# A gated cross-attention block with experts: exponents turned through DRAM, squares on ScalarE, indicators turned in the tail

## The chip, the cores and the metric

The kernel runs on one core of one Trainium2 chip. The metric is the device time of one execution in microseconds; the kernel before has a median of 922.94 us in 3 runs (922.24 to 925.48).

## The reference

There are B = 16 batches of S = 256 tokens with D = 512 features. What is computed, cut to what matters:

```python
x = x + tanh(g_xattn) * softmax(layernorm(x) @ Wq @ (ctx @ Wk).T / sqrt(D)) @ (ctx @ Wv)
n = layernorm(x)                                   # the second norm
probs = softmax(n @ gate_w + gate_b, axis=1)       # over the 256 tokens of a batch, 8 experts
vals, idx = top_k(probs, 2)
y = relu(relu(relu(n @ w1 + b1) @ w2 + b2) @ w3 + b3)   # of each expert
v[e] = sum over all tokens of y[e] * (vals of the token, if e is among its two)
x = x + tanh(g_ffn) * (ind @ v)                    # ind: 1 for the two chosen experts
```

All is float32 at the interface. Large products are made in three matmuls of a rounded type (high x high, high x low, low x high), so each operand is split into a high part, which ScalarE copies, and a low part, which VectorE or GpSimd subtracts.

## The kernel before, in words

The kernel has an attention part over the batches, an expert part over tiles of 352 token slots, and a tail that adds the experts' sums to the rows and stores them. Each engine has its own queue and its own order, written out by hand: a function `batch(b, parity)` for each engine lists what the engine does while batch b is in its middle, and `pipeline` runs it for b = -1 to 2 as single code, for b = 3 to 12 as a loop of five rounds of two, and for b = 13 and 14 as single code; batch 15 is written out behind it, mixed with the first expert tiles. Semaphores join the queues. In the loop the argument is a register, so `late(m)` and `by_dve(m)` are true there.

**TensorE** in batch b: the scores of b into PSUM bank 0 (`scores`), the values (`values`, context times Wv) into banks 3 and 4, the gate logits of b-2 (`gate_logits`, L1553 to L1557), the four transposes of b's exponents (`pt_transposes`, L1512, back into bank 0), A times x of b+1 (`x_times_a`; A is Wq Wk^T), the transposed gate probabilities of b-2 (L1574), and P times V of b (`p_times_v`) with the ranks of b-2 in its middle (`ranks`: L1501 and L1502 count tokens of each expert, L1504 twice turns the indicators of 128 tokens into rows by expert, three copies of them, 24 rows). For batches 12 to 15 it also transposes the rows of the second norm (L1443).

**VectorE** in batch b: the maximum of the scores and the bias of the exponent (`exp_bias`, L1015, L1019), the low parts of the gate rows (L1047), of x and of V, the first norm's statistics of b+1 (L999, L1004), the gate softmax of b-2, the low part of P, the best two of 8 experts (`two_best`, L1131 to L1142), the slots of the pairs (`slots`, L1057 to L1076, the first of which copies the turned indicators from PSUM into `ind24`), and then `attended`: the residual add (L1118), the block transposes of the gate rows of b-1 (L1042, 32x32 blocks) and the second norm's statistics of b.

**ScalarE**: the exponents with their sums (L756), the normalised rows of b-1 (L822), and the high parts. **GpSimd**: the small arithmetic of both norms (L639 to L658), the low part of the context (L662), and four indirect stores of the pairs (L672). **SyncE** issues all other transfers in order: context of b+1 (L464), x of b+3 (L472), the store of the normalised rows of b-1 (L450), x transposed of b+2 (L480), and the gate rows of b-1 read back from DRAM in four parts (L458) so that 32x32 block transposes finish a full transpose.

In **the tail** 32 matmuls (L1776) multiply `ind24` with the experts' sums over eight PSUM banks in turn; VectorE adds 26 of the results to the rows (L1419), ScalarE and GpSimd six, and SyncE stores them by batch (L613).

Of the kernel before, what the change touches and what calls it, by code (L numbers as in the profile page):

```python
# [103 lines left out]

def by_pe(m):

    return isinstance(m, int) and GATE_BLOCKS <= m < B
# [15 lines left out]
def flamingo_block(nc, x, x_t, ctx_t, g_xattn, g_ffn, wq_t, wk_t, wv, gate_w, gate_b,  # L123
# [10 lines left out]
    rows_dram = nc.dram_tensor("rows_dram", (TILE, D), F32).ap()  # L134
    w_dram = [w1, w2, w3]
# [3 lines left out]
    with ExitStack() as ctx:  # L139
# [33 lines left out]
        ind24 = alloc(ctx, "ind24", [3 * E, TOK], BF16)  # L173
# [14 lines left out]
        with ExitStack() as ph:  # L188
# [22 lines left out]
            alloc(ph, "experts_own_room", [P, EXPERTS_OWN // 4 - TH * D - S // QB * P - DC * S], F32)  # L211
# [13 lines left out]
            rn2 = alloc(ph, "rn2", [P, 4, RC], F32)  # L225
            mhalf = alloc(ph, "mhalf", [P, RC], F32)
# [16 lines left out]
            ind3 = alloc(ph, "ind3", [P, RC, 3, E], BF16)  # L243
# [51 lines left out]
        with ExitStack() as ph:  # L295
            vs_rest = alloc(ph, "vs_rest", [P, DC, E], F32)
            v3 = alloc(ph, "v3", [P, DC, 3, E], BF16)
            v_rows = alloc(ph, "v_rows", [P, 2, D], F32)
            v24 = alloc(ph, "v24", [3 * E, D], BF16)

# [27 lines left out]
        R_IND = bR[0:3 * E, 0:S]  # L328
# [51 lines left out]
        h_los = [sem(f"h_los{n}") for n in range(2)]  # L380
        bn_step, gate_step = sem("bn_step"), sem("gate_step")
# [3 lines left out]
        last_done = sem("last_done")  # L385
        o_done, out_sent = sem("o_done"), sem("out_sent")
# [10 lines left out]
        def sends_by_end(n):  # L397
            return sum(1 for m in range(B) if buf(m, m % 2) == n)

# [30 lines left out]
        def _(sp):  # L430
# [21 lines left out]

            def load_gate_rows(m):
                need(sp, xn2_out, 16 * (m + 1))
                need(sp, gt_ready, m)
                for q in range(NQ):
                    rows = xn2_dram[bass.ds(m * S, S), q * P:(q + 1) * P].rearrange("(g b) d -> b g d", b=QB)
                    sp.dma_start(gate_rows[q * QB:(q + 1) * QB], rows).then_inc(gate_rows_in, 16)  # L458

            def batch(b, parity):  # L460
# [6 lines left out]
                if exists(b + 3, B):  # L467
                    need(sp, x_in, (b + 3) * 16)
                    if isinstance(b, int) and b + 3 == 2:
                        sp.wait_ge(a_mm, DC)  # L470
                        sp.wait_ge(s_wv_lo, 1)
                    sp.dma_start(x_all[:, bass.ds(b + 3, 1)], x_v[bass.ds(b + 3, 1)].rearrange("a p c d -> p a c d")  # L472
                                 ).then_inc(x_in, 16)

# [143 lines left out]
        def _(pool):  # L618
# [40 lines left out]

            def context_low(m):  # L660
                need(pool, c_his, m + 1)
                pool.tensor_tensor(c_lo[:], c_raw[:], c_hi[:].bitcast(F32), ALU.subtract).then_inc(c_los, 1)  # L662
# [12 lines left out]
            def batch(b, parity):  # L675
                if isinstance(b, int) and b == BATCHES[0]:
                    context_low(0)
                    norm1_scale(0)
                elif exists(b + 1, B):
                    norm1_scale(b + 1)  # L680
                    context_low(b + 1)
                if isinstance(b, int) and b == KNOWN + 2:
                    gather(0)
                if exists(b - 2, B):
                    send_pairs(b - 2, parity)
                if exists(b, B):
                    norm2_scale(b)
# [62 lines left out]
        def _(act):  # L750
            def exp(m):

                need(act, nbias_ready, 2 * (m + 1))
                need(act, tp_done, m)
# [19 lines left out]

            def pt_high(m):
                need(act, tp_done, m + 1)
# [39 lines left out]
            def norm2(m):  # L816
# [3 lines left out]
                need(act, xn2_out, 16 * m)  # L820
                for c in range(RC):
# [3 lines left out]

            def batch(b, parity):
                if by_dve(b - 2):
                    gt_high_late(b - 2)
                if exists(b, B):
                    exp(b)  # L830
                if exists(b - 1, B):
# [132 lines left out]

            act.wait_ge(vt_done, 1)
            act.activation(v24[:, D // 2:], bank[1][0:3 * E, 0:D // 2], ACT.Copy).then_inc(v24_ready, 1)
            for n in filter(by_pool, range(B * RC)):
                act.wait_ge(o_done, n + 1)
                need(act, res_pool, pool_rows(n) - 1)
                act.activation(v_rows[:, (n // 4) % 2], bank[n % 8][:], ACT.Copy).then_inc(res_copied, 1)  # L970
# [3 lines left out]
        def _(dve):  # L974
# [63 lines left out]

            def gate_blocks(m):
# [14 lines left out]
            def slots(m, parity):  # L1054
                k = buf(m, parity)
                dve.wait_ge(rank_done, m + 1)
                dve.tensor_copy(ind24[:, bass.ds(m * S, S)], R_IND).then_inc(slot_step, 1)  # L1057
# [49 lines left out]

            def attended(m):
# [17 lines left out]
            def two_best(m):  # L1126
# [7 lines left out]
                for c in range(RC):  # L1134
# [7 lines left out]
                dve.tensor_tensor(ind3[:], oh[:, :, 0].unsqueeze(2).broadcast_to([P, RC, 3, E]),  # L1142
                                  oh[:, :, 1].unsqueeze(2).broadcast_to([P, RC, 3, E]), ALU.add).then_inc(top_step, 1)

            def batch(b, parity):
                if exists(b, B):
                    exp_bias(b)
                if in_time(b - 2) and b - 2 > LATE_GATE:
# [31 lines left out]
                if exists(b, B):  # L1180
# [68 lines left out]
            def bn_before(m, first_norm):  # L1249

                if first_norm:
                    seconds = m - 1 if not isinstance(m, int) else max(0, m - 1)
                    return RC * (m + seconds)
                firsts = m + 2 if not isinstance(m, int) else min(B, m + 2)
                return RC * (m + firsts)
# [159 lines left out]
            for n in range(B * RC):  # L1415
                if not by_pool(n):
                    dve.wait_ge(o_done, n + 1)
                    row = x_all[:, n // RC, n % RC]
                    dve.tensor_tensor(row, bank[n % 8][:], row, ALU.add).then_inc(res_dve, 1)  # L1419
# [3 lines left out]
        def _(pe):  # L1423
# [54 lines left out]
            def values(m, c):  # L1478
# [3 lines left out]
                need(pe, x2_done, 2 * m)  # L1482
                split_product(bV[c][:], cols(c_hi, c_lo, c * P, P), cols(wv_hi, wv_lo, 0, D), v_done)
# [13 lines left out]
            def ranks(m):  # L1497

                need(pe, top_step, NTOP * (m + 1))
                ind = ind3[:, :, 0]  # L1500
                pe.matmul(R_RANK, tri_half[:], ind, start=True, stop=True)  # L1501
                pe.matmul(R_TOT, ones_half[:], ind, start=True, stop=True)  # L1502
# [3 lines left out]
                last.then_inc(rank_done, 1)  # L1506
# [38 lines left out]
            def gate_logits(m):  # L1545

                if isinstance(m, int) and m == 0:
                    pe.wait_ge(s_gw_lo, 1)
                need(pe, gt_los, 2 * (m + 1))
                need(pe, slot_step, NSTEP * (m - 1) + 4)  # L1550


                pe.matmul(bR[0:GLO + E, 0:S], gw[:, 0], gt_hi[:, 0], start=True, stop=False)  # L1553
                for i in range(DC):
                    pe.matmul(R_LOGIT, gw[:, i, 0:E], gt_lo[:, i], start=False, stop=False)  # L1555
                for i in range(1, DC):
                    last = pe.matmul(bR[0:GLO + E, 0:S], gw[:, i], gt_hi[:, i], start=False, stop=(i == DC - 1))  # L1557
                last.then_inc(gate_done, 1)
# [18 lines left out]
            def batch(b, parity):  # L1577
# [14 lines left out]
                if exists(b, B):  # L1592
# [170 lines left out]

            pe.wait_ge(v_step, 1 + 4)
# [5 lines left out]
            for n in range(B * RC):  # L1770

                if n >= 8 and by_pool(n - 8):
                    pe.wait_ge(res_copied, pool_rows(n - 7))
                elif n >= 8:
                    pe.wait_ge(res_dve, dve_rows(n - 7))
                pe.matmul(bank[n % 8][:], ind24[:, n * P:(n + 1) * P], v24[:], start=True, stop=True  # L1776
# [44 lines left out]
```

## Time and profile before

| | us |
|---|---|
| median of 3 runs | 922.94 |
| profiled execution | 923.53 |
| its span | 921.8 |
| TensorE busy | 904.5 (98%) |
| VectorE busy | 715.9 (78%) |
| ScalarE busy | 502.3 (54%) |
| GpSimd busy | 285.0 (31%) |

An engine's busy time is the union of its instructions; the rest of the span it waits or issues. The profile gives a matmul's start as recorded, its end as modelled, so the step from one start to the next tells what a matmul holds. The chain that ended last lies on TensorE for 92% of the span, on VectorE for 4%. The attention part takes the first 346 us or so, the tail the last 28.

### The profile page before, as it was taken

Reading aid. Unit: us, or ns where it says so; the run is one execution under the profiler, and the core shown is the slowest. Engines: PE = TensorE matmul, PEld = TensorE weight load, DVE = VectorE, ACT = ScalarE, POOL = GpSimd, SP = SyncE. Lnnn points to the kernel's source line nnn. Section 1 sums busy time; section 2 is a strip of 40 time slices with the busy share of each in tenths; the row PEclk is TensorE's granted clock in tenths of the full one; section 3 lists DMA queues with packets and bytes.
Section 4 is the critical chain, followed back from the end, with each engine's and each line's share of the span. In section 5 each row is a group of like instructions: output and inputs, shape, how many; then the busy total and the mean of one; then the engine's idle time right before and its main releaser. Section 6 shows DMA issues by size and latency. Waiting matters only on the chain.

```text
span 921.8 us, 18677 instructions
## 1 busy us (share of the span) xinstructions
PE 904.5 (98%) x5650; PEld 850.4 (92%) x5650; DVE 715.9 (78%) x1305; ACT 502.3 (54%) x695; POOL 285.0 (31%) x314
## 2 busy tenths in 40 slices
PE   9999999999999999999999999999999999999985
PEld 6989888888888889999999999999999999999981
DVE  6668888888888787867777777777777777777756
ACT  5354544455444477646666666666666666666521
POOL 4234545655455648721111111111111111110003
PEclk9999999999999999999999999999999999999995
DMA  7434443334432555377757888953753753752009
GB/s 240 161 117 141 155 158 116 114 127 162 157 102 70 141 128 141 98 181 215 194 178 192 243 249 240 250 167 109 190 166 110 193 163 110 192 165 57 17 17 364
DMA packets 105412, 144.95 MB, mean 157 GB/s; under 512 B 29729, under 2 KB 70433, under 8 KB 102177
## 3 DMA queue, kind: packets, MB, share of 16 engines
q1 hardware_dynamic: 97952, 127.15, 45.8%
q0 software_dynamic: 7424, 17.38, 7.1%
q8 instruction: 17, 0.28, 0.1%
q14 instruction: 19, 0.15, 0.1%
HBM read 112.95 MB, written 31.53 MB: 157 GB/s over the span
## 4 chain that ended last, share of the span: by engine, by line
PE 92%; DVE 4%; POOL 1%; issue 1%; ACT 1%; DMA 0%; DVEq 0%; SPq 0%; POOLq 0%; ACTq 0%
PE bank L1429 29%; PE bank L1431 28%; PE bank L1430 28%; DVE x_all L1419 2%; POOL slot_pair L672 1%; PE bank L1555 1%; PE bank L1512 1%; PE bank L1557 1%; PE bank L1574 1%; PE bank L1711 0%; DMA wk_raw<-in_wk_t 0%; PE bank L1443 0%; PE bank L1463 0%; PE bank L1464 0%; PE bank L1504 0%
## 5 line engine op out<-in xcount | busy, mean ns | idle before, releaser
L1429 PE MATMUL bank<-h_hi,w_hi 128*128 128x352 f32 x744 | 241.3, 324 | 0.0
L1431 PE MATMUL bank<-h_hi,w_lo 128*128 128x352 f32 x744 | 240.1, 323 | 0.0
L1430 PE MATMUL bank<-h_lo,w_hi 128*128 128x352 f32 x744 | 239.0, 321 | 0.0
L702 POOL DMA_INDIRECT xg<-xn_dram,idx x72 | 85.2, 1183 | 366.6 <-DMA idx<-slot_pair 351.5
L1007 DVE TENSOR_TENSOR w_lo<-w_raw,w_hi 128x2048 fp32r<-128x2048 f32 (+1 forms) x74 | 165.8, 2240 | 23.9 <-ACT w_hi L879 17.9
L896 ACT ACTIVATE h<-bank,bias 128x352 f32<-128x352 f32 x192 | 96.0, 552 | 138.6 <-PE bank L1431 111.2
L879 ACT ACTIVATE w_hi<-w_raw 128x2048 fp32r<-128x2048 f32 x71 | 135.5, 1908 | 36.8 <-PE bank L1431 32.4
L1007 DVE TENSOR_TENSOR h_lo<-h,h_hi 128x704 fp32r<-128x704 f32 x88 | 78.1, 888 | 84.0 <-ACT h_hi L902 84.0
L1429 PEld LDWEIGHTS bank<-h_hi,w_hi 128*128 128x128 f32 x744 | 139.8, 188 | 0.1
L1430 PEld LDWEIGHTS bank<-h_lo,w_hi 128*128 128x128 f32 x744 | 139.7, 188 | 0.0
L1431 PEld LDWEIGHTS bank<-h_hi,w_lo 128*128 128x128 f32 x744 | 139.3, 187 | 0.0
L1429 PE MATMUL bank<-et_hi,w_hi 128*128 128x352 f32 x376 | 121.4, 323 | 0.0
L1430 PE MATMUL bank<-et_lo,w_hi 128*128 128x352 f32 x376 | 120.4, 320 | 0.0
L1431 PE MATMUL bank<-et_hi,w_lo 128*128 128x352 f32 x376 | 120.4, 320 | 0.0
L672 POOL DMA_INDIRECT slot_pair<-pair,slot_u x64 | 68.4, 1069 | 72.3 <-DVE pair L1076 50.9
L902 ACT ACTIVATE h_hi<-h 128x704 fp32r<-128x704 f32 x96 | 76.2, 794 | 4.4 <-PE bank L1557 0.6
L1430 PEld LDWEIGHTS bank<-et_lo,w_hi 128*128 128x128 f32 x376 | 70.7, 188 | 0.0
L1429 PEld LDWEIGHTS bank<-et_hi,w_hi 128*128 128x128 f32 x376 | 70.5, 187 | 0.0
L1431 PEld LDWEIGHTS bank<-et_hi,w_lo 128*128 128x128 f32 x376 | 70.4, 187 | 0.0
L1429 PE MATMUL bank<-xt_hi,a_hi 128*128 128x256 f32 x240 | 69.1, 288 | 0.0
L1430 PE MATMUL bank<-xt_lo,a_hi 128*128 128x256 f32 x240 | 67.9, 283 | 0.0
L1431 PE MATMUL bank<-xt_hi,a_lo 128*128 128x256 f32 x240 | 67.8, 283 | 0.0
(221 smaller groups left out, 1744.0 us busy)
## 6 DMA issues: line engine op xcount, KB each, us to landing
w_raw<-in_w SPq DMA_DIRECT2D x24, 1024.0 KB
xq<-rows_dram SPq DMA_DIRECT2D x80, 176.0 KB
w_raw<-in_w SPq DMA_DIRECT2D x48, 256.0 KB
rows_dram<-xg SPq DMA_DIRECT2D x20, 512.0 KB, 3.3
wb<-slot_pair SPq DMA_DIRECT2D x24, 352.0 KB
xt_raw<-in_x_t SPq DMA_DIRECT2D x16, 512.0 KB, 3.8
c_raw<-in_ctx_t SPq DMA_DIRECT2D x16, 512.0 KB, 4.1
x_all<-in_x SPq DMA_DIRECT2D x16, 512.0 KB
```

What stands on the lines that cost most here:

```text
L672: pool.indirect_dma_start(slot_pair, bass.IndirectOffsetOnAxis(ap=slot_u[:, k, n:n + 1], axis=0), pair[:, k, n], None).then_inc(pair_sent[ ...
L702: pool.indirect_dma_start(xg[0:n, c], None, rows, bass.IndirectOffsetOnAxis(ap=idx[0:n, c, 0:1], axis=0)).then_inc(gathered, 16)
L879: act.activation(w_hi[n][:], w_raw[n][:], ACT.Copy).then_inc(w_his[n], 1)
L896: act.activation(h[:, oc], layer_banks(n, m)[oc][:, 0:TILE], ACT.Relu, bias=bias[n][:, oc:oc + 1]).then_inc(relu_done[n], 1)
L902: act.activation(h_hi[n][:, 2 * k:2 * k + 2], h[:, 2 * k:2 * k + 2], ACT.Copy).then_inc(h_his[n], 1)
L1007: dve.tensor_tensor(dst, src, hi.bitcast(F32), ALU.subtract).then_inc(done, 1)
L1419: dve.tensor_tensor(row, bank[n % 8][:], row, ALU.add).then_inc(res_dve, 1)
L1429: pe.matmul(out_ap, lh, rh, start=(i == 0), stop=False)
L1430: pe.matmul(out_ap, lh, rl, start=False, stop=False)
L1431: last = pe.matmul(out_ap, ll, rh, start=False, stop=(i == n - 1))
L1512: last = pe.transpose(bS[:, k * S + c * P:k * S + (c + 1) * P], pexp[:, c, k * P:(k + 1) * P], ident[:])
L1555: pe.matmul(R_LOGIT, gw[:, i, 0:E], gt_lo[:, i], start=False, stop=False)
```

## The change

The exponents of the loop's batches (3 to 12) are no longer transposed by TensorE. SyncE writes them to DRAM in runs of 64 floats and reads them back in another order (`turn_p`), and VectorE finishes with 32x32 block transposes (`p_blocks`). The keys of a batch then stand in another order, and the values are made in that order too (weights of every second column). For batches 2 to 12 the second norm's mean comes as an accumulator of the residual add, and its variance from squares summed by ScalarE (`squares`). The indicators stay by rows in `ind_all` and are turned by TensorE in the tail, two batches at a time (`turn_indicators`), and copied by ScalarE; the tail's matmuls use six banks in place of eight. The orders of ScalarE and VectorE in the loop are written anew (`loop_batch`), with the block transposes of the gate rows two batches back, the slots between the two residual adds, and `values` waiting for each half of the residual by itself. The gate's matmuls begin with the high parts before the wait for the low ones.

```diff
+p_dram = nc.dram_tensor("p_dram", (RC * NQ, P, QB * RC), F32).ap()
...
 # SyncE, batch(b), behind the load of x of b+3
+def turn_p(m):
+    for c in range(RC):
+        sp.wait_ge(exp_done, RC * m + c + 1)
+        sp.dma_start(p_dram[c * NQ:(c + 1) * NQ].rearrange("q p d -> p q d"),
+                     pexp[:, c].rearrange("p (q d) -> p q d", q=NQ)).then_inc(p_out, 16)
+    sp.wait_ge(p_out, 16 * RC * (m - PT_FIRST + 1))
+    sp.wait_ge(pt_los, m)
+    sp.dma_start(p_rows[:], p_dram.rearrange("(c q) (b g) d -> (q b) c (g d)", c=RC, b=QB)).then_inc(p_in, 16)
...
 # GpSimd
+def norm2_mean(m):
+    pool.wait_ge(x2_done, RC * (m + 1))
+    pool.tensor_scalar(mean2[:], sum2[:], -1.0 / D, None, ALU.mult).then_inc(ln2_mean, 1)
+def norm2_scale_of_squares(m):      # first in batch(m + 1)
+    pool.wait_ge(ln2_stat, RC * (m + 1))
+    pool.tensor_scalar(rn2[:, 0, :], square2[:], 1.0 / D, EPS, ALU.mult, ALU.add).then_inc(ln2_small, 1)
+    pool.tensor_tensor(rn2[:, 1, :], rn2[:, 0, :], mhalf[:], ALU.pow).then_inc(ln2_small, 1)
+    pool.tensor_tensor(rn2[:, 3, :], mean2[:], rn2[:, 1, :], ALU.mult).then_inc(ln2_small, 2)
...
 # ScalarE
+def pt_high_of_blocks(m):
+    act.wait_ge(pv_done, RC * m)
+    act.wait_ge(pt_ready, RC * (m - PT_FIRST + 1))
+    act.activation(pt_hi[:], pt_raw[:], ACT.Copy).then_inc(pt_his, 1)
+def squares(m):
+    act.wait_ge(ln2_mean, m - PT_FIRST + 2)
+    for c in range(RC):
+        act.activation(unread[:, c], x_all[:, bass.ds(m, 1), c].rearrange("p a d -> p (a d)"), ACT.Square,
+                       bias=mean2[:, c:c + 1], accum_out=square2[:, c:c + 1]).then_inc(ln2_stat, 1)
+def loop_batch(b):
+    exp(b); gt_high_late(b - 2); squares(b - 1); v_high(b); gate_low(b - 2); norm2(b - 1)
+    gate_exp(b - 2); pt_high_of_blocks(b); context_high(b + 1); qa_high(b + 1); xt_high(b + 2)
...
 # VectorE
+def p_blocks(m):
+    dve.wait_ge(p_in, 16 * (m - PT_FIRST + 1))
+    dve.wait_ge(pt_his, m)
+    for c in range(RC):
+        dve.transpose(pt_raw[:, :, c * P:(c + 1) * P].rearrange("p k (b g) -> p g k b", b=QB),
+                      p_rows[:, c].rearrange("p (g i k) -> p g k i", i=QB, k=RC)).then_inc(pt_ready, 1)
+def loop_batch(b, parity):
+    exp_bias(b); gate_blocks(b - 2); xt_low(b + 1); gt_low_late(b - 2); norm1_stats(b + 1)
+    v_low(b); gate_maximum(b - 2); p_blocks(b); gate_scale(b - 2); pt_low_of_blocks(b)
+    two_best(b - 2); qa_low(b + 1); residual(b, lambda: slots(b - 2, parity))
...
 # TensorE
-for c in range(RC):                 # end of ranks(m)
-    last = pe.matmul(bR[0:3 * E, c * P:(c + 1) * P], ind3[:, c].rearrange("p r e -> p (r e)"),
-                     ident_half[:], start=True, stop=True)
...
-if exists(b, B):
+if exists(b, B) and not by_blocks(b):
     pt_transposes(b)
...
+def turn_indicators(k):             # 0 and 1 ahead of the wait for the sums, then at n % 4 == 2
+    if k >= 2:
+        pe.wait_ge(ind24_done, k - 1)
+    for i in range(2 * RC):
+        rows = ind_all[:, 2 * k + i // RC, i % RC].rearrange("p r e -> p (r e)")
+        last = pe.matmul(turn_banks[k % 2][0:3 * E, i * P:(i + 1) * P], rows, ident_half[:], start=True, stop=True)
+    last.then_inc(turned, 1)
```

## Rows read from the trace of the kernel before

**Rows 1.** Stretch, us; PE, PEld, DVE, ACT, POOL busy; clock, DMA share, GB/s.

```profile
158.00:177.50 19.50, 19.50 (x129) 17.08 (x129) 16.65 (x44) 9.34 (x17) 10.74 (x14) 1.00 0.41 133
```

**Rows 2.** TensorE in time, one batch: start us, us, engine, line, operation.

```profile
155.91 0.28 PE L1429 MATMUL bank<-c_hi,qa_hi 128*128 128x256 f32 x1
...
164.28 0.31 PE L1553 MATMUL bank<-gt_hi,gw 128*40 128x256 f32 x1
...
165.25 0.60 PE L1512 MATMUL bank<-ident,pexp 128*128 128x128 f32 x4
165.60 0.36 PE L1429 MATMUL bank<-xt_hi,a_hi 128*128 128x256 f32 x1
...
171.52 0.40 PE L1574 MATMUL bank<-ident,probs 8*128 8x8 f32 x2
...
173.50 0.17 PE L1502 MATMUL bank<-ind,ones_half 128*128 128x16 bf16 x1
173.60 0.28 PE L1504 MATMUL bank<-ident_half,ind 128*24 128x128 bf16 x2
173.81 0.50 PE L1429 MATMUL bank<-v_hi,pt_hi 128*128 128x512 f32 x1
...
175.31 0.28 PE L1429 MATMUL bank<-c_hi,qa_hi 128*128 128x256 f32 x1
```

**Rows 3.** The chain of waits, one batch: start us, us in the chain, what.

```profile
87.75 0.44 PE bank L1512 x4
```

**Rows 4.** VectorE in time, the same batch.

```profile
158.02 2.03 DVE L1042 STREAM_TRANSPOSE gt_raw<-gate_rows 128x1024 f32<-128x1024 f32 x1
...
161.89 0.69 DVE L1015 TENSOR_REDUCE smax<-bank 128x2 f32<-128x512 f32 x1 [0.28 <-issue]
...
162.91 1.23 DVE L1047 TENSOR_TENSOR gt_lo<-gt_raw,gt_hi 128x1024 fp32r<-128x1024 f32 x1
...
165.19 1.28 DVE L999 BATCH_NORM_STATS2 st<-x_all 128x6 f32 x2
...
167.57 1.29 DVE L1007 TENSOR_TENSOR v_lo<-bank,v_hi 128x512 fp32r<-128x512 f32 x2 [0.70 <-ACT v_hi L768]
...
172.07 0.24 DVE L1131 MAX8 top<-bank 128x8 f32<-128x8 f32 x2 [0.21 <-PE bank L1574]
...
173.20 0.21 DVE L1142 TENSOR_TENSOR ind<-oh 128x48 bf16<-128x48 f32 x1
```

**Rows 5.** ScalarE in time, the same batch.

```profile
162.91 0.56 ACT L756 ACTIVATE pexp<-bank,nbias,rn 128x256 f32<-128x256 f32 x1 [1.71 <-DVE nbias L1019]
...
163.92 0.20 ACT L756 ACTIVATION_READ_ACCUMULATOR pexp<-bank,nbias,rn 128x1 f32 x1
165.53 1.52 ACT L822 ACTIVATE xn<-x_all,rn 128x512 f32 x2 [1.42 <-POOL rn L658]
```

**Rows 6.** GpSimd in time, the same batch.

```profile
164.31 1.02 POOL L658 TENSOR_TENSOR rn<-rn 128x2 f32<-128x2 f32 x1
...
170.17 2.40 POOL L662 TENSOR_TENSOR c_lo<-c_raw,c_hi 128x1024 fp32r<-128x1024 f32 x1 [1.30 <-ACT c_hi L773]
```

**Rows 7.** Gate rows load, line 458: from issue to landing.

```profile
DMA to landing us min/median/max: 2.4/2.7/3.1
```

**Rows 8.** Stretches of 1 us: short rows, then large rows.

```profile
173.00:174.00 1.00, 1.00 (x8) 0.48 (x7) 0.97 (x3) 0.24 (x1) 0.00 (x0) 1.00 0.88 198
...
168.00:169.00 1.00, 1.00 (x10) 1.00 (x10) 1.00 (x3) 0.95 (x3) 0.60 (x3) 1.00 0.95 389
```

**Rows 9.** The tail: TensorE in time, then a stretch.

```profile
896.65 0.39 PE L1766 MATMUL bank<-ident_half,v 128*24 128x128 bf16 x4 [2.64 <-DVE v L1410]
...
897.50:913.60 16.10, 13.62 (x32) 4.01 (x32) 15.62 (x26) 3.59 (x6) 7.68 (x6) 0.51 0.84 339
```

**Rows 10.** TensorE in time, transposes of the second norm, batch 13.

```profile
282.68 1.23 PE L1443 MATMUL bank<-ident,xn 128*128 128x128 f32 x8 [0.93 <-ACT xn L822]
```

**Rows 11.** ScalarE in time, the first instruction.

```profile
0.78 1.28 ACT L859 ACT_TABLE_LOAD   x1 [0.78 <-PEq L1812]
```

More of the change, by code:

```diff
@@ L753, in exp @@
                 need(act, nbias_ready, 2 * (m + 1))
-                need(act, tp_done, m)
+                if not by_blocks(m):
+                    need(act, tp_done, turned_by_pe(m))
+                need(act, pt_his, m)
                 for c in range(RC):
@@ L1106, in gate_scale, with residual @@
                 dve.tensor_scalar(probs[:], R_LOGIT, gsum[:, 1:2], None, ALU.mult).then_inc(probs_ready, 1)
+            def residual(m, between=None):
+                dve.wait_ge(exp_done, RC * (m + 1))
+                dve.reciprocal(rsum[:], ssum[:]).then_inc(coef_ready, 1)
+                dve.wait_ge(coef_ready, 2 * m + 1)
+                dve.tensor_scalar(coef[:], rsum[:], tg_attn[:, 0:1], None, ALU.mult).then_inc(coef_ready, 1)
+                dve.wait_ge(coef_ready, 2 * m + 2)
+                dve.wait_ge(ln2_small, 4 * m)
+                wait_alone(dve, "dve")
+                for c in range(RC):
+                    if c == 1 and between is not None:
+                        between()
+                    row = x_all[:, bass.ds(m, 1), c].rearrange("p a d -> p (a d)")
+                    dve.wait_ge(pv_done, 2 * m + c + 1)
+                    dve.scalar_tensor_tensor(out=row, in0=bV[c][:], scalar=coef[:, c:c + 1], in1=row,
+                                             op0=ALU.mult, op1=ALU.add, accum_out=sum2[:, c:c + 1]).then_inc(x2_done, 1)
             def attended(m):
@@ L1481, in values @@
                     pe.wait_ge(c_los, 1)
-                need(pe, x2_done, 2 * m)
-                split_product(bV[c][:], cols(c_hi, c_lo, c * P, P), cols(wv_hi, wv_lo, 0, D), v_done)
+                if not isinstance(m, int) or m > 0:
+                    need(pe, x2_done, RC * (m - 1) + c + 1)
+                if by_blocks(m):
+                    keys = ([t[:, i, c::RC] for i in range(DC)] for t in (c_hi, c_lo))
+                else:
+                    keys = cols(c_hi, c_lo, c * P, P)
+                split_product(bV[c][:], tuple(keys), cols(wv_hi, wv_lo, 0, D), v_done)
             def values_with_ranks(m, c, ranked):
@@ L1761, in _ @@
             tile_pipeline(pe, tile, tiles_in_use(pe))
+            def turn_indicators(k):
[3 more added lines that the diff above has]
+                    rows = ind_all[:, 2 * k + i // RC, i % RC].rearrange("p r e -> p (r e)")
+                    out = turn_banks[k % 2][0:3 * E, i * P:(i + 1) * P]
+                    last = pe.matmul(out, rows, ident_half[:], start=True, stop=True)
+                last.then_inc(turned, 1)
+            pe.wait_ge(slot_step, NSTEP * B)
+            turn_indicators(0)
+            turn_indicators(1)
             pe.wait_ge(v_step, 1 + 4)
```

157 lines of the change are left out of this document (123 added, 34 removed).

## The prediction

> **What bounds the kernel now.** I read the table of busy shares first, then the stretches, then single engines in time. One batch of the attention part takes about 19.4 us: its score products begin at 155.91 and the next batch's at 175.31 [rows 2]. In a window of 19.5 us TensorE is busy for all of it, at the granted clock 1.00 (full, 2.4 GHz), while VectorE has 16.65 us, ScalarE 9.34 and GpSimd 10.74 [rows 1]. The reader is to see in the timeline of TensorE that each start follows the one before at the pitch of the products, with nothing between. So an instruction taken from TensorE in this part shortens the run by what it held the queue, as long as the other engines keep their dates; an instruction moved to ScalarE or VectorE costs nothing until a date is missed. The chain that ended last gives the same: the four transposes of the exponents stand in it with 0.44 us a batch [rows 3].
>
> **The sum is made on the profiled execution**, 923.53 us (span 921.8). It is 0.6 us above the median of the runs, 922.94.
>
> **1. Four transposes of the exponents, batches 3 to 12.** Removed: 0.44 us each batch [rows 3]. The timeline shows the same hold: they begin at 165.25, the products after them at 165.60, and these open with a matmul of 0.36 instead of 0.28 us [rows 2]. Bounds 0.35 and 0.44; ten batches at 0.44 give **-4.4 us**.
>
> **2. Two of the four small matmuls of the ranks, all 16 batches.** The pair that transposes the indicators begins at 173.60 and the next product at 173.81, 0.21 us [rows 2]. Some of that is the turn to the next product, which stays: the step before the pair is 0.10 (173.50 to 173.60). Bounds 0.11 and 0.21; I take 0.15, in the middle: 16 x 0.15 = **-2.4 us** (-1.8 to -3.4). The product ahead of the ranks often ends before the indicators are there; that wait stays, since it hangs on the transposed probabilities of TensorE itself and the 1.3 us of VectorE behind them.
>
> **3. The same 32 transposes in the tail.** The first two groups of four stand ahead of TensorE's wait for the expert sums, 2.64 us of idleness. The others are 24 matmuls and 6 copies by ScalarE. From 897.5 on the DMA engines are busy at 0.84 with 339 GB/s while VectorE adds for 15.62 of 16.10 us, and TensorE's matmuls run ahead of it at the clock 0.51 [rows 9]. Four more of 128 columns per four output rows stay under what the stores take for these. So 0, bounds 0 and +1.
>
> **4. The order of the gate's matmuls** (high parts first, then the wait for the low ones) removes nothing: the eight take 0.97 us, 164.28 to 165.25, back to back. 0.
>
> **5. The new dates inside a batch**, from the start of its scores (155.91 is 0); the durations without a group of their own are of steps of 0.2 to 0.8 us in the same timelines. TensorE without 1 and 2 comes to the gate at 8.4 (164.28), to A times x at 9.3, to the transposed probabilities at 15.1 (171.52 less 0.44), to P times V at 15.5 and to the next scores at 18.8.
> VectorE: today its maximum starts at 6.0 (161.89) because the block transposes (2.03) and the second norm's statistics stand ahead [rows 4]. With these gone it can start when the scores end, 3.1; the bias is there at 4.1. Then block transposes 2.03, two subtractions (162.91 to 165.19, 2.28), first norm 1.7, low part of V 1.3 and gate maximum 0.8: it reaches the new transposes of P at 12.15. These move 512 elements; 1024 take 2.03 [rows 4], so 1.05 (bounds 1.0 and, as their writes are strided, 2.1).
> ScalarE: both exponents take 1.21 (162.91 to 164.12), so they end at 5.4 [rows 5]. High part of the gate rows to 7.3. The squares are two passes over 512 elements; two normalising passes take 1.52 [rows 5], with the accumulator reads (0.20) 1.75, to 9.0. High part of V to 10.1. GpSimd's three small operations (0.26, 0.72, 1.02, with waits 2.4; the last of the old four [rows 6]) give the scale at 11.5, the normalising ends at 13.1, the gate's exponent at 13.6, P's high part at 14.2; VectorE's low part at 15.0, **0.45 us before TensorE asks at 15.5**.
> Behind: the best two after the transposed probabilities take 1.34 (172.07 to 173.41, rows 4), both subtractions of the next query 1.3, so 18.4 against 18.8. Context high part 15.2, GpSimd's low part 2.40 [rows 6], 17.7 against 18.8. The residual adds are 0.75 each with an accumulator read of some 0.14, the slots between them 1.3: 21.7, when the next scores end (21.8). Every date is met, the nearest by 0.1 to 0.4 us. I count 0 for all of it; the bounds are -1.0 (VectorE reaches the maximum earlier) and +0.5 a batch.
>
> **6. P through DRAM.** SyncE issues two writes (128 KB each) at 5.0 and 5.5, waits, and issues a read of 256 KB. The gate rows, 128 KB in runs of 512 bytes, land 2.4 to 3.1 us after their issue, 2.7 in the middle [rows 7]. I take 3.1 for the second write and 3.0 for the larger read: 5.5 + 3.1 = 8.6, and 11.6: before VectorE comes at 12.15. The date from which TensorE waits is 15.46 - 1.05 - 0.65 - 0.75 = 13.0. The round trip may take 7.6 us; I estimate 6.2, with bounds 4.9 (twice the shortest landing) and 9.3 (a write at twice the longest, a read at the longest). The writes are in runs of 256 bytes, which the trace of before has nowhere. In the stretch of gate rows (runs of 512 bytes) 198 GB/s stand beside a share of 0.88, against 389 GB/s at 0.95 for large rows [rows 8]; halved again, 256 KB take 2.3 us instead of 1.2, of which about half lies before the last issue: +0.5, still in time. Behind P in SyncE's queue stand the store of the normalised rows (ready at 13.1, when P's issues are long over) and then the gate rows: 13.2 and two landings of 3.1, with 2 us for four issues, make 21.4, used at 22.9.
> The Trainium skill (DMA: Bandwidth & Descriptors, Specifications) says that transfers need 512 bytes for line rate and are read, modified and written below it. It speaks against this change; were the data's 1.2 us to cost twice its time for it, the round trip would be an estimated 7.4 us and still 0.2 inside. The trace shows the lower rate of short runs, not a step at 512.
>
> **7. The weights of V's products** are read at a stride of two elements. The transposes that read every fourth one last 1.23 us for eight, at most 0.15 each [rows 10]; a product of 512 columns holds TensorE 0.25 (six in 1.50, 173.81 to 175.31). The load hides. 0.
>
> **Sum:** 923.53 - 4.4 - 2.4 = 916.7, less the 0.2 to 0.6 by which this execution is above the median: **916.4**. Bounds of 1 and 2 (-5.3 to -7.8), of 3 and of small stalls give 914.5 to 918.3 as this case's own range.
>
> **Rivals.**
> (a) *P comes late.* Place: VectorE's wait for the read, ahead of gate scale, low part of P and so TensorE at 15.5. Each us beyond 7.6 is paid ten times. For: 256-byte runs are untested here, and the context and x loads (1 MB) are issued shortly before. Against: by the dates above they go out right behind the gate rows, at 18.5 and 19.2, and P's first write of the next batch at 23.8. At 8.3 us the gain is gone, from 8.8 on it is slower by over 0.5%; at 9.0 us it is 10 x 1.4 - 6.8 = +7.2, **930 us**.
> (b) *The tight dates give most back.* 0.1 to 0.4 us of slack with some twenty semaphore waits in the chain of 5: 0.4 us a batch lost leaves -2.8, **920.5 us**. For: squares, scale and normalising now stand in one row ahead of P's high part. Against: each duration is from a row and ScalarE gains 2 us at the exponent.
> (c) *Squares need another function table.* One table load is seen, 1.28 us [rows 11], ahead of exponent, tanh, relu and copies alike. If Square is not in it, two loads a batch, 2.6 us, fall into ScalarE's chain with 0.45 of slack: 10 x 2.1 - 6.8 = +14, **938 us**.
> For this the Trainium skill (ScalarE: Activation LUTs, Table sets) says that cheap functions stand in every set, and does not name Square among them; a switch of sets costs 2.66 us by the same page, which would give an estimated 965 us. The trace's single load agrees with the rule for relu and copy.
> (d) *More gain.* Today the product before the ranks waits in every second batch; a VectorE that is early frees that: another -1.5, **913.5 us**.
>
> **Chances.** Forecast 0.62, (d) 0.05, (b) and mild (a) 0.18, (a) 0.11, (c) and weights that are slow at a stride 0.04. A measurement here tells about 0.5% (4.6 us) from no change. Faster by more (under 918.3): 0.67; within: 0.18; slower: 0.15. The range 913.5 to 924 holds the forecast, most of (d) and the better part of (b).
>
> **What would show it.** In the changed profile: scores every 18.8 us in batches 3 to 12; no line of exponent transposes there; the ranks' step to the next product under 0.2; ScalarE's first exponent about 4.2 after the scores; P's read landed before 12.2; one table load. Wrong would be a TensorE idle before P times V or before the scores that names VectorE's low part, or VectorE waiting for the read of P; a VectorE that waits for TensorE between the final adds would refute step 3.

## The result and the profile after

The changed kernel takes 941.32 us (median of 4 runs, 940.29 to 942.58) against 922.97 of the kernel before: ratio 1.0185, 95% interval 1.0166 to 1.0204. It is slower; the forecast was 916.4 us, with a range up to 924. The profiled execution took 942.33 us with a span of 940.4.

Where the span grew is read from TensorE's starts in the two traces (start of a batch's scores to the next ones); the tail is counted from VectorE's first add:

| stretch, us | before | after | difference |
|---|---|---|---|
| batches 3 to 12 (the loop) | 193.56 | 207.15 | +13.59 |
| batch 13 | 21.43 | 22.70 | +1.27 |
| batch 14 and all before batch 3 | 99.78 | 99.45 | -0.33 |
| scores of batch 15 to the first add of the tail | 583.21 | 584.80 | +1.59 |
| tail | 23.78 | 26.31 | +2.53 |

The loop by windows, first after, then before (stretch; PE, PEld, DVE, ACT, POOL busy; clock, DMA share, GB/s):

```profile
78.15:285.30 207.15, 189.26 (x1202) 166.68 (x1200) 172.53 (x426) 108.70 (x210) 96.30 (x130) 0.99 0.53 149
```

```profile
78.30:271.86 193.56, 193.37 (x1262) 170.40 (x1260) 165.57 (x430) 93.35 (x170) 104.47 (x130) 1.00 0.41 133
```

TensorE has less work and is no longer always busy: 18 us of the loop it waits. The waits name for whom (after; engine, line, whom: us in total, times, longest):

```profile
ACT pt_hi L857 <- DVE pt_raw L1166: 17.5, 10, 5.0
PEld bank L1678 <- DVE ind L1295: 15.7, 14, 1.7
DVE pt_raw L1166 <- DMA p_rows<-p_dram: 14.8, 10, 4.7
...
PE bank L1678 <- DVE ind L1295: 10.0, 9, 1.3
```

So two things are late: P's read in DRAM, and the indicators on which the ranks hang.

**P late.** SyncE's queue in batch 6, whose scores start at 140.71 (after; start us, us), and the landing of all ten reads:

```profile
145.49 0.93 SPq L500 DMA_DIRECT2D p_dram<-pexp  x2
149.83 0.36 SPq L505 DMA_DIRECT2D p_rows<-p_dram  x1
```

```profile
DMA to landing us min/median/max: 3.5/4.3/7.7
```

The writes go out at 4.8 and 5.3 us after the scores (forecast 5.0 and 5.5); the read goes out only at 9.1 and in this batch needs 7.7 us. It landed 12.4 to 16.8 us after the scores, against a turning date of 13.0. P times V is forecast at 15.5 and starts at 15.56 wherever P is in time; its delays in the ten batches are 1.49, 0, 1.01, 3.86, 0.98, 1.07, 0, 0, 0, 0, together 8.4 us.

What else is in flight: GpSimd's four indirect DMAs, which send the pairs of the ranks. First the same batch of the changed kernel, then one of the kernel before whose scores start at 155.91 (the first and the last of the four, and what they wait for):

```profile
144.08 0.21 POOL L721 TENSOR_SCALAR mean<-sum 128x2 f32<-128x2 f32 x1 [5.19 <-DVE x_all L1258]
144.91 1.07 POOL L745 DMA_INDIRECT slot_pair<-pair,slot_u  x1 [0.63 <-issue]
...
149.06 1.10 POOL L745 DMA_INDIRECT slot_pair<-pair,slot_u  x1 [0.30 <-issue]
```

```profile
157.15 1.08 POOL L672 DMA_INDIRECT slot_pair<-pair,slot_u  x1 [4.22 <-DVE pair L1076]
...
161.06 0.96 POOL L672 DMA_INDIRECT slot_pair<-pair,slot_u  x1 [0.30 <-issue]
```

Before, they ran from 1.2 to 6.1 us after the scores. The change moved them to 4.2 to 9.5, because the mean of the second norm now stands ahead of them and waits for the residual add. So they lie beside P's writes and the issue of P's read.

**Indicators late.** VectorE, then GpSimd, in the same batch (after):

```profile
159.39 0.69 DVE L1130 TENSOR_TENSOR pt_lo<-pt_raw,pt_hi 128x512 fp32r<-128x512 f32 x1 [0.23 <-ACT pt_hi L857]
...
160.47 0.17 DVE L1288 FIND_INDEX8 topi<-top,bank 128x8 uint32<-128x8 f32 x1
...
160.61 0.16 DVE L1288 FIND_INDEX8 topi<-top,bank 128x8 uint32<-128x8 f32 x1
160.81 2.02 DVE L1290 TENSOR_TENSOR oh<-topi,iota_e 128x32 f32<-128x32 uint32 x1
162.86 0.17 DVE L1295 TENSOR_TENSOR ind<-oh 128x16 bf16<-128x16 f32 x1
```

```profile
160.38 2.39 POOL L735 TENSOR_TENSOR c_lo<-c_raw,c_hi 128x1024 fp32r<-128x1024 f32 x1 [6.98 <-ACT c_hi L852]
```

The one-hot comparison takes 0.19 us in the loop before; here it lasts until GpSimd's low part of the context ends (162.77). That low part waits for ScalarE's high part of the context, which stands behind P's high part: the later P is, the later it runs and the longer it holds the comparison. The first row of each group, over the loop (after, then before):

```profile
L1290 DVE TENSOR_TENSOR oh<-topi,iota_e x9: 1187/1737/2018, 96.2 to 262.6; 128x32 f32<-128x32 uint32 x9
```

```profile
L1137 DVE TENSOR_TENSOR oh<-topi,iota_e x9: 191/192/193, 95.5 to 250.3; 128x32 f32<-128x32 uint32 x9
```

From P times V to the ranks it is 1.49 us unhindered (1.50 in batches 13 and 14) and 2.5 to 3.0 here: 13.0 us in ten batches. A batch with neither wait would take 15.56 us to P times V, 1.49 to the ranks and 1.51 to the next scores, 18.56 in all (the shortest that any run shows is 18.57, in e5 and e9). Ten of these are 21.5 us less than the 207.15 measured, and the two waits make 21.4 of it. The Trainium skill (SBUF — State Buffer, Who interferes with whom) says that a VectorE instruction with two SBUF inputs contends with a GpSimd instruction that reads SBUF, and that the later one waits for the whole of the other. The trace agrees: the comparison is held to 0.1 us of the other's end, while the searches of indices ahead of it, at 160.47 and 160.61 with their data in PSUM, take their usual 0.17.

**The clock in one batch.** TensorE stood for 3.30 us before the probabilities of batch 6. Windows: the wait, the products after it, the ones after the ranks:

```profile
156.00:159.30 3.30, 0.01 (x1) 0.02 (x1) 1.55 (x4) 0.57 (x2) 0.00 (x0) 1.00 0.54 199
...
160.10:163.10 3.00, 2.94 (x7) 1.83 (x7) 2.78 (x9) 2.32 (x4) 2.39 (x1) 0.50 0.62 168
163.10:164.60 1.50, 1.50 (x8) 1.27 (x9) 1.46 (x4) 0.00 (x0) 0.00 (x0) 0.95 0.42 109
```

At 0.50 (1.2 GHz) a product of 512 columns takes 0.43 instead of 0.23 us. Here that is hidden, since the ranks wait for the indicators anyway.

**The tail.** TensorE in time, a window with the tail's clock, then the chain that ended last (after):

```profile
914.20 0.60 PE L1943 MATMUL bank<-ident_half,ind_all 128*24 128x128 bf16 x4
914.74 1.88 PE L1964 MATMUL bank<-v,ind 24*128 24x512 bf16 x4
916.55 0.60 PE L1943 MATMUL bank<-ident_half,ind_all 128*24 128x128 bf16 x4
```

```profile
914.20:929.00 14.80, 14.80 (x51) 4.90 (x51) 13.62 (x22) 5.91 (x10) 4.61 (x4) 0.50 0.82 332
```

```profile
929.24 0.61 ACT v_rows L1093
929.85 0.07 issue
929.92 1.27 POOL x_all L823
931.19 0.40 issue
931.59 1.29 POOLq L170
```

Four rows take TensorE 2.35 us with the turns of the next ones, 1.81 of it for the rows alone, and the profile shows it busy all the time at the granted clock 0.50, so it doesn't wait for one of the six banks; before, GpSimd's rows, one in four, came every 1.71 us, with VectorE the one that was always busy [rows 9]. And the span now ends with GpSimd: its closing drain runs from 931.59 to 940.16, while the last store, issued at 933.18, landed at 938.1. Before, the drain (911.84 to 920.45) ended 0.9 us ahead of the last store.

### The profile page after: what moved, and what is told of

The parts are those of the page before. It is cut to its first block, busy times and chain, and to the rows that moved or that the text cites. A ratio compares the mean times of both kernels' runs of the same rounds, so it can differ in the third digit from the quotient of the medians.

```text
span 940.4 us, 18773 instructions
## 1 busy us (share of the span) xinstructions
PE 903.3 (96%) x5610; PEld 848.8 (90%) x5610; DVE 720.6 (77%) x1303; ACT 523.6 (56%) x747; POOL 277.1 (29%) x314
## 4 chain that ended last, share of the span: by engine, by line
PE 80%; DMA 6%; DVE 5%; issue 3%; POOL 2%; ACT 1%; SPq 1%; POOLq 0%; DVEq 0%; ACTq 0%
PE bank L1601 25%; PE bank L1603 25%; PE bank L1602 24%; DMA p_rows<-p_dram 3%; DMA p_dram<-pexp 2%; DVE oh L1290 2%; POOL slot_pair L745 1%; PE bank L1964 1%; DMA idx<-slot_pair 1%; ACT pexp L835 1%; PE bank L1615 0%; DVE topi L1288 0%; DMA wk_raw<-in_wk_t 0%; PE bank L1635 0%; DVE pt_raw L1166 0%
## 5 line engine op out<-in xcount | busy, mean ns | idle before, releaser
L779 POOL DMA_INDIRECT xg<-xn_dram,idx x72 | 87.3, 1212 | 364.8 <-DMA idx<-slot_pair 349.1
L745 POOL DMA_INDIRECT slot_pair<-pair,slot_u x64 | 74.9, 1171 | 32.1 <-issue 21.7
```

The costliest lines, as they stand in the source:

```text
L745: pool.indirect_dma_start(slot_pair, bass.IndirectOffsetOnAxis(ap=slot_u[:, k, n:n + 1], axis=0), pair[:, k, n], None).then_inc(pair_sent[ ...
L779: pool.indirect_dma_start(xg[0:n, c], None, rows, bass.IndirectOffsetOnAxis(ap=idx[0:n, c, 0:1], axis=0)).then_inc(gathered, 16)
```

## The experiments

"Loop" is batches 3 to 12, as above. The kernel before is in every comparison on the same chip, at 925.6 to 925.8 us there, so medians of the table are compared with that and not with 922.97. The last three columns come from the one execution that was profiled.

| kernel | median us | ratio, 95% interval | loop | batch 13 | tail |
|---|---|---|---|---|---|
| e1 context early | 940.06 | 1.0163 [1.0143, 1.0182] | 201.35 | 24.19 | 25.34 |
| e2 no trip | 927.40 | 1.0022 [1.0012, 1.0031] | 191.40 | 23.89 | 26.51 |
| e3 both | 923.52 | 0.9983 [0.9969, 0.9996] | 188.21 | 22.70 | 25.90 |
| e4 before, low part late | 932.22 | 1.0070 [1.0053, 1.0087] | 198.97 | 21.16 | 23.82 |
| e5 e1, sends moved | 926.27 | 1.0010 [0.9994, 1.0026] | 189.75 | 20.03 | 26.33 |
| e6 e1, long writes | 943.91 | 1.0194 [1.0177, 1.0210] | 207.21 | 24.21 | 26.17 |
| e7 indicators alone | 923.52 | 0.9976 [0.9966, 0.9986] | 189.89 | 20.77 | 25.87 |
| e8 e7, last row | 921.13 | 0.9961 [0.9948, 0.9974] | 190.00 | 20.78 | 24.30 |
| e9 e1, sends first | 937.23 | 1.0147 [1.0124, 1.0169] | 198.95 | 25.45 | 26.52 |
| e10 e9, last row | 935.79 | 1.0126 [1.0103, 1.0150] | 198.85 | 26.83 | 24.41 |

**Context early (e1).** The changed kernel, with ScalarE's high part of the context ahead of the second norm, so that GpSimd's low part runs before the one-hot comparison:

```diff
                 gate_low(b - 2)
+                context_high(b + 1)
                 norm2(b - 1)
                 gate_exp(b - 2)
                 pt_high_of_blocks(b)
-                context_high(b + 1)
```

> The changed kernel with one move: in ScalarE's loop order the high part of the next context stands before the second norm and no longer behind the high part of P. Same work, right output. Theory C (collision): in the changed kernel the product before the ranks waits 1.0 to 1.5 us in each of batches 3 to 12, because VectorE's comparison that makes the one-hot rows is held until GpSimd's low part of the context ends. Now that low part ends at about 15.2 us after the start of the scores, before the comparison at 16.6 or later, so the comparison takes 0.19 us and the ranks come 1.5 us behind P times V: 13 us less, 928 us. Rival L (lateness): the ranks wait because VectorE comes late from the wait for P; then the comparison stays at its place and less than 3 us are gained, 939 us or more.

The collision is gone (comparison 0.191 to 0.196 us, P times V to ranks 1.5 in most batches), but P landed later than in the changed kernel, 14.4 to 14.7 in five batches and 16.8 in batch 6 (the changed kernel has one at 14.5, three at 13.9 to 14.0 and 16.8). The total missed its expectation by 12 us and came out as its rival's did, though the collision is gone. The loop gained 5.8 of 13.0 us: P's delays grew from 8.4 to 12.9 us, and the slow clock took some 2.5 of its own in batch 6. Batch 13 took 1.5 us more. In batch 6 the clock now costs by itself (window after P times V began at 156.4):

```profile
156.40:159.00 2.60, 2.52 (x6) 1.84 (x6) 2.34 (x13) 1.44 (x2) 0.00 (x0) 0.50 0.77 214
```

**No trip (e2) and both (e3).** P's writes and read are left out, and VectorE turns the exponents from their own tile, so the exchange of blocks between partitions is missing and the results differ:

```diff
-                if by_blocks(b):
-                    turn_p(b)
...
-                                  p_rows[:, c].rearrange("p (g i k) -> p g k i", i=QB, k=RC)).then_inc(pt_ready, 1)
+                                  pexp[:, c].rearrange("p (g i k) -> p g k i", i=QB, k=RC)).then_inc(pt_ready, 1)
```

> The changed kernel without the way of P through DRAM: SyncE issues neither the writes nor the read, and VectorE's block transposes take the exponents where ScalarE left them. This leaves out the exchange between the blocks, so P is not fully transposed and the numbers that follow differ. Theory T (trip): VectorE never waits for P, P times V begins 15.6 us after the scores in all ten batches, 8.4 us less; the collision stays, at 1.0 to 1.1 us a batch as in batches 9 to 12 of the changed kernel, which takes 13.1 down to 10.5: 930.5 us. Rival (P's date is not what holds TensorE): less than 3 us.

> Both edits, early context and no way through DRAM (the exchange between the blocks is left out). If trip and collision are all that the loop loses, a batch takes 18.6 us instead of 20.7, 21.5 us less: 920 us, still only 3 us below the kernel before because of the tail (+2.5) and the hand-over to batches 13 to 15 (+2.5). If a third wait takes their place, it shows as a period above 18.8.

The trip costs 1.6 to 1.8% (e2 against the changed kernel, e3 against e1; 15 to 17 us): it is the main cause. In e2 P times V starts at 15.56 in all ten batches, and the loop is 15.75 us shorter: the 8.4 of P's delays, and 7.3 of the collision, which a late P had made longer. The comparison takes 0.48 to 0.78 us there and the collision costs 5.7 us; the expectation had 10.5, so e2 came out faster than expected. Moving the low part (e3) takes these 5.7 away, but only 3.2 of them stay won: VectorE's low part of P now runs beside GpSimd's low part, and P times V starts 0.25 us later:

```profile
148.01 1.79 DVE L1128 TENSOR_TENSOR pt_lo<-pt_raw,pt_hi 128x512 fp32r<-128x512 f32 x1 [0.20 <-ACT pt_hi L855]
```

**The collision alone (e4).** The kernel before, with one more subtraction of 512 elements on GpSimd ahead of the low part, which pushes its start from 13.9 to 14.4 us after the scores to 15.1 to 15.6:

```diff
+                if not isinstance(m, int):
+                    pool.tensor_tensor(scratch[:], c_raw[:, 0:2], c_hi[:, 0:2].bitcast(F32), ALU.subtract)
                 pool.tensor_tensor(c_lo[:], c_raw[:], c_hi[:].bitcast(F32), ALU.subtract).then_inc(c_los, 1)
```

> The kernel before, with one more subtraction of 512 elements on GpSimd (result unread) ahead of its low part of the context in batches 3 to 12. It ends the low part 1.3 us later, at 17.6 to 17.9 us after the scores began, well before the next scores (19.3) that need it. Theory C: it now overlaps VectorE's comparison at 16.9 to 17.1, which is held 0.7 to 0.9 us longer; the ranks and the period follow: +6 to +9 us, 930 us. Rival (no collision): the low part meets its date, so nothing moves, within 1 us of 923.

The collision appears, a little under its expectation of +6 to +9 us: +5.4 us in the loop, the comparison 0.49 to 0.89 us instead of 0.19. The total is 6.6 us above the kernel before on the same chip.

**Why P is late: sends moved (e5), long writes (e6).** Beside P's trip GpSimd issues four indirect DMAs, the pairs of the ranks. e5 moves them behind GpSimd's low part of the context, one batch later; e6 writes P in runs of 1 KB and reads it in runs of 256 bytes:

```diff
+                if by_blocks(b) or b == PT_END:
+                    send_pairs(b - 3, 1 - parity)
                 if by_squares(b):
                     norm2_mean(b)
-                if exists(b - 2, B):
+                if exists(b - 2, B) and not by_blocks(b) and b != PT_FIRST - 1:
                     send_pairs(b - 2, parity)
```

```diff
-                    sp.dma_start(p_dram[c * NQ:(c + 1) * NQ].rearrange("q p d -> p q d"),
-                                 pexp[:, c].rearrange("p (q d) -> p q d", q=NQ)).then_inc(p_out, 16)
+                    sp.dma_start(p_dram[:, c], pexp[:, c]).then_inc(p_out, 16)
```

> The kernel with the context's high part early (mean 940.1 us; its read of P was issued 8.9 to 10.0 us after the scores' start and landed 12.6 to 16.8), and with GpSimd's four indirect DMAs of a loop batch moved from 3.6 to 8.4 us after the scores' start to behind GpSimd's low part of the context (about 15.2 to 20.3), one batch later. Theory S (these scattered writes share the DMA engines with P's write and read: in batch 7, whose four were issued at 1.99 to 5.91 us, the read took 2.92 us): read issued by 8.9, landed by 12.0 in every batch, periods 18.85, batches 3 to 12 188.5 us instead of 202.1, total about 926.5 us. Rival R (it is the reading of what was just written, whatever runs beside it): reads still 3.7 to 7.2 us, batches 3 to 12 over 198 us, total 936 to 940. If the sends cover the one-hot comparison now, its 0.19 us will show it.

> The kernel with the context's high part early, but P is written to DRAM in runs of 1 KB (one row of a token) instead of 256 bytes, and read in runs of 256 bytes by four transfers, the form of the gate rows, instead of one in runs of 1 KB. Theory W (runs of 256 bytes in the write make the write late and the read after it slow): write landed 3.1 us after its issue (8.4), the last of four reads issued at 9.9 to 10.0 (0.5 us each) and landed 2.8 us on, at 12.8; periods 18.9 to 19.1, batches 3 to 12 about 190 us, total about 928 us. Rivals R and S (reading what was just written; the indirect DMAs beside it): the reads land at 14 to 17 in most batches, total 938 to 942.

Landing of P's reads, min, median and max, in e1, e5 and e6:

```profile
DMA to landing us min/median/max: 2.9/4.6/7.2
```

```profile
DMA to landing us min/median/max: 2.6/2.7/2.8
```

```profile
DMA to landing us min/median/max: 2.3/3.8/6.4
```

e5 decides for the read: with the sends elsewhere all ten reads take 2.6 to 2.8 us, with the writes still in runs of 256 bytes, and the kernel gains 13.8 us against e1. So reading what was just written is not slow in itself. e6 is slower than e1 (1.0194 against 1.0163). Its longer runs do let the writes land sooner, for its first read goes out at 8.9 us (median) and e1's at 9.6; but four reads take longer to issue, the last goes out at 10.2 to 11.3, and they land late beside the sends. As e6 only moves the short runs from the write to the reads, it can't price them by itself. The effect goes both ways: the sends land in 2.6 us (median) in e2, without a trip beside them, and in 3.7 in e1. How they hold each other up stays open. The Trainium skill (DMA: Bandwidth & Descriptors, Queues, rings and completion order) says that a transfer's semaphore lands only after every earlier write of that DMA engine, across its queues, which would make P's landing wait for the scattered writes; no run here tells that from slower packets.

The writes are another matter: without sends beside them they still land late in e5. Batch 3, then batch 7, whose scores start at 155.15:

```profile
83.05 0.94 SPq L500 DMA_DIRECT2D p_dram<-pexp  x2
85.67 0.36 SPq L505 DMA_DIRECT2D p_rows<-p_dram  x1
```

```profile
155.49 0.37 SPq L526 DMA_DIRECT2D x_all<-in_x  x1
160.09 0.93 SPq L500 DMA_DIRECT2D p_dram<-pexp  x2
166.30 0.36 SPq L505 DMA_DIRECT2D p_rows<-p_dram  x1
```

In batch 3 the second write lands 2.05 us after its issue, with the load of x landed long before. In the other nine it takes 2.9 to 5.7 us, and the load of x, issued ahead of P on the same queue, lands only 6.6 to 10.7 us after the scores. That load takes 6.8 to 10.3 us there, now that the sends are beside it, and 4.0 to 4.8 in batches 4 to 12 of the changed kernel. So two batches of e5 take 19.4 and 20.1 us. Whether the loads hold the writes, as rival (a) feared, wasn't tried. The runs of e5 also spread wider than the others, from 922.13 to 930.14 us, and its profiled execution, at 923.57, is one of the faster. Even so the whole change, without the collision and with quick reads, is no faster than the kernel before (1.0010).

**The indicators alone (e7), GpSimd's last row (e8).** The kernel before, with only the indicators kept by rows and turned in the tail; e8 gives row 31 of the tail to VectorE:

```diff
         def by_pool(n):
-            return n >= 8 and n % 4 == 3
+            return 8 <= n < 31 and n % 4 == 3
```

> The kernel before with one part of the change alone: indicators kept by rows and turned in the tail. By the traces: in the loop 0.3 us of the ranks' pair go in 15 batches, about -4.8 us; the tail grows by 2.5 us (TensorE's turns at 1.2 GHz in the rows' pace 1.7 of 2.1 to 2.6 hidden; then the end set by GpSimd's drain 8.6 us behind its last row instead of the last store). Sum -2.3, about 920.6 us. Rival (the hand-over to the expert tiles takes 1 to 3 us back, as in the other runs): 922 to 924, no gain.

> The same as the indicators alone, but the last of GpSimd's rows of the residual in the tail, row 31, is added by VectorE instead. Theory D (the end of the span is GpSimd's drain, some 7.3 us behind the end of its last addition): the drain starts 1.7 us earlier, VectorE ends 0.6 us later, the end goes to the last store, landed 4.9 us after its issue: 1.3 to 1.7 us less than the indicators alone, about 919.2 us. Rival (the end is set by the stores and the drain only waits for them): the same time as the indicators alone, or 0.6 us more.

e7 gains 2.2 us against the kernel before, as expected; its loop is 3.67 us shorter, 0.37 a batch, and its tail 2.1 longer. In e8 GpSimd's drain runs from 910.22 to 918.82, 1.3 us earlier than in e7, and the tail is 1.6 us shorter, as expected, though the drain still ends last, 0.3 us behind the last store. e8 is the fastest kernel of the study, 0.4% below the kernel before.

**Sends first (e9, e10).** The sends stay, but go ahead of the second norm's mean:

```diff
-                if by_squares(b):
-                    norm2_mean(b)
                 if exists(b - 2, B):
                     send_pairs(b - 2, parity)
+                if by_squares(b):
+                    norm2_mean(b)
```

> The kernel with the context's high part early, but GpSimd issues its four indirect DMAs of a batch before the mean of the second norm instead of behind it: from about 2.5 us after the scores' start (the slots are written at 2.5) to 7.3, not 3.6 to 9.3; nothing else is moved. Theory S (the last indirect DMA beside P's read makes it late): as in the one batch whose sends were issued at 1.99 to 5.91, the read takes 2.7 to 3.0 us and lands by 12.6 in every batch; periods near the 18.8 us of the kernel without the trip, batches 3 to 12 about 189 us, total about 924 us. Rival R2 (any indirect DMA between the loads and P's write makes P's write and read late, early or not): P lands at 14 to 16 in several batches, total 932 or more.

> The same, with row 31 of the residual in the tail added by VectorE instead of GpSimd, as in the kernel that took the indicators alone from 0.9976 to 0.9961: 1.4 us less than the sends first, about 922.5 us. It also says whether the trip pays at all once nothing makes P late: TensorE has 4 x 0.11 us less to do in ten batches than in the indicators alone with the last row (921.1 us), so under that reasoning about 918; if the loop's periods stay at 18.8 against the 18.95 there, the two are within 1 us.

Half of it came true: the reads take 2.6, 3.3 and 5.2 us (min, median, max) and land by 13.2 in eight of ten batches. But the total missed by 13 us. The mean comes at 8.1 to 8.3 us after the scores in eight batches instead of 3.4 at the latest, and ScalarE's squares wait for it (e9, one batch):

```profile
182.98 1.06 ACT L874 ACTIVATE gt_hi<-gt_raw 128x1024 fp32r<-128x1024 f32 x1 [0.94 <-DVE gt_raw L1176]
185.68 0.72 ACT L864 ACTIVATE unread<-x_all,mean 128x512 f32 x1 [1.63 <-POOL mean L721]
```

All of ScalarE's row moves by that, P's high part with it: P times V starts at 16.9 to 17.0 in eight batches. So the chain of squares, scale and normalising has little slack, as step 5 and rival (b) of the prediction said; in the changed kernel itself it holds (P times V at 15.56 in e2), and only the late mean of e9 breaks it. The expectation had the sends over by 7.3 and no price for the mean behind them. e10 is 1.4 us below e9, as expected, and 13 us above its expected total for the same reason.

**The kernel before again (e11).**

> The kernel before, unchanged, profiled once more. From the last batch's scores (batch 15) to the tail's first row it took 583.2 us in its first trace and 584.6 to 587.7 in the kernels changed since. If that stretch is 584.5 or more here, the difference belongs to the execution and not to the change; if it is 583.2 again, the change lengthened it.

It took 927.15 us, and its stretch from batch 15 to the tail 587.04 against 583.21 in its first trace; loop (193.59) and tail (23.80) are the same to 0.03. So the +1.59 of the result's table lies within what two executions of one kernel differ by; nothing of it can be put down to the change.

## Why the prediction was wrong, step by step

**Step 6 failed, and decides the case.** It took 3.1 us for the second write and 3.0 for the read, from the landings of the gate rows [rows 7]. Measured are 3.3 to 3.9 for the write and 4.3 (3.5 to 7.7) for the read. The term that failed is the read's 3.0. The gate rows are the wrong model: nothing of GpSimd's is in flight beside them, and four indirect DMAs are beside P. The step looked at SyncE's queue and at the context and x loads, never at GpSimd's sends: the trace of before has them from 1.2 to 6.1 us after the scores, so that their last ones would lie beside P's writes, and the new order of the mean and the residual adds pushed them on to 9.5. Rival (a) named the right wait, but gave as its reasons the short runs and the loads, not the sends; its 9.0 us of round trip came out as 7.1 to 11.5. For the read this is shown by e5. The short runs, which the rule on 512 bytes speaks of, aren't what made it late; e6's longer writes land 0.7 us sooner, near the 0.5 that the step had allowed for short runs. The time the trip may take was given as 7.6 us; its own dates (13.0 less 5.5) make it 7.5.

**Step 5 failed in one place.** "Every date is met" checked GpSimd's low part of the context against the next scores only (17.7 against 18.8). It runs at 15.4 at the earliest, beside the one-hot comparison, which before came 0.4 to 0.8 us after its end (16.93 against 16.3 in every second batch). The cost is 13.0 us with P late, 5.7 with P in time (e2), and +5.4 when put into the kernel before (e4). The same holding stood in the trace of before, where the last batch's comparison runs beside GpSimd's work for the expert tiles:

```profile
362.70 0.90 DVE L1137 TENSOR_TENSOR oh<-topi,iota_e 128x32 f32<-128x32 uint32 x1
363.63 1.66 DVE L1142 TENSOR_TENSOR ind<-oh 128x48 bf16<-128x48 f32 x1
```

The other dates held: exponents over at 5.3 (forecast 5.4), transposed probabilities 15.23 (15.1), P times V 15.56 (15.5) where P is in time. The squares take 0.71 us each, as counted.

**Step 1 was a little too large, step 2 too small.** The shortest batches are 19.25 us before and 18.90 in e7, so the ranks gave 0.35 (forecast 0.15, upper bound 0.21). P times V starts at 15.90 in e7 and at 15.56 in the changed kernel when P is in time, so the exponents gave 0.34 (forecast 0.44, lower bound 0.35). From the ranks to the next scores it is 1.84 us before and 1.51 in e7: the pair held TensorE longer than the 0.21 us between its start and the next one's. Before, short waits made the loop 1.0 us longer than ten of its shortest batches; they are what rival (d) hoped for.

**Step 3 failed: +2.5 instead of 0 to 1.** TensorE at 1.2 GHz needs 2.35 us for four rows and four turns and so sets the pace, and the end goes to GpSimd's drain, which the prediction had not priced since another end hid it by 0.9 us. e8 shows the second part: without it the tail is 1.6 us shorter.

**Not in the prediction: batch 13**, +1.27 us. GpSimd's sends stand ahead of the second norm's scale, as before, but now end at 9.2 us after the scores and not at 6.1; the transposes of the norm wait 2.58 us for ScalarE there, 0.93 before [rows 10]. With the sends moved (e5) the batch takes 20.03, below before. The link is read from the traces; no run changed this alone.

**Steps 4 and 7 and rival (c).** One table load is in the trace after, so Square needs no other table. V's products at a stride of two keep 0.23 us each. Step 4 shows no cost by itself; it wasn't tried alone.

**Sum as it came:** the removals and the short waits gave -7.9 in the loop (forecast -5.9); P late +8.4, indicators late +13.0 (the clock of batch 6 in it), batch 13 +1.3, tail +2.5, the execution +1.6, the rest -0.3: 18.6 of span.

## What to carry to other kernels

Before a new DRAM round trip is priced by the landings of another transfer, list everything that is in flight at its own time, the indirect DMAs of GpSimd first, and compare like with like. When an instruction of VectorE or GpSimd moves, check its new place against the two-input instructions of the other engine, not only against the one that waits for its result. The small edit alone (e7, e8) held what the large one lost: a bundle of edits is worth its parts' tests.

## What the runs showed of the hardware

- Four indirect DMAs of GpSimd beside a DRAM round trip stretch a read of 256 KB from 2.6 to 2.8 us (e5) to 3.5 to 7.7 (changed kernel), though their queue fills 0.6% of the DMA engines' time.
- A VectorE subtraction or comparison from SBUF waits out GpSimd's of 2.4 us: 0.19 becomes up to 2.02 us (changed kernel), 0.69 becomes 1.79 (e3).
- GpSimd's closing drain took 8.6 us in each trace looked at and starts with its last addition: with the last store landing 5.0 us after its issue, as in all traces but e1's (6.4), it stays hidden only if that addition starts some 3.7 us before this issue.
- After a wait of 3.3 us TensorE's granted clock was 0.50 for the 3.0 us behind it (batch 6 of the changed kernel).
